# Self attention as a stream of pairs that picks its five scores from PSUM, and a rotary stage with a Silu gate and two sets of score banks

### What is the reference?

```python
# in the first block; x is already normalized, H = 16 heads of 8
q = k = v = split_heads(x)
scores = einsum('bhqd,bhkd->bhqk', q, k) * (1.0 / sqrt(128))
_, idx = top_k(scores, 5)                 # u = ceil(log(65)) = 5
scores = where(mask_of(idx), scores, -inf)
out = merge_heads(einsum('bhqk,bhkd->bhqd', softmax(scores), v))
x = layernorm(x + out @ self_out_w.T + self_out_b, ln1_g, ln1_b)
...
# the fifth block
Q, K, V = proj(wq, bq), proj(wk, bk), proj(wv, bv)
Q, K = rope(Q), rope(K)
scores = einsum('bhqd,bhkd->bhqk', Q, K) / sqrt(8)
pd = sigmoid(x.mean(axis=1) @ wd.T + bd)
log_decay = log(1.0 - exp2(-5.0 - 8.0 * pd))
scores = scores + clip(k_pos - q_pos, 0) * log_decay
out = einsum('bhqk,bhkd->bhqd', softmax(scores), V)
mu, var = mean and variance of each head over its 64 rows and 8 columns
on = ((out - mu) / sqrt(var + 1e-05)) * gamma + beta
return silu(x @ wg.T + bg) * on @ wo.T + bo
```

### What was edited?

Self attention is written like the rotary stage. Its front normalizes and transposes all groups, builds keys masked to four heads (32 partitions each) and values with a column of ones; then pairs follow one another, the scores of even pairs in banks 0 and 1 and those of odd pairs in banks 2 and 3. ScalarE writes the exponential of all scores; MAX8 and MATCH_REPLACE8 read the scores in PSUM; the last three of the eight values found are overwritten with a huge number that matches nothing, and the five matched scores become -1e30. ScalarE takes the exponential of this copy as well, and TensorE transposes the difference, by a product with the identity and one with its negative. The row sums come from the ones. The residual and the bias are added by TensorE, and the gain and bias of LayerNorm by ScalarE after the transpose. The feed-forward stage takes its residual by a product with the transposed copy in place of an addition on VectorE.

In the rotary stage the gate and the decay logits come from one product and a Silu, with the average over rows taken from the logits. Scores fill two banks, in two halves that take turns with other work, and pairs alternate between two sets. The value bias is added to the mixed heads. The inverse root of the head norm is a logarithm and an exponential on ScalarE in place of a power on GpSimd.

```diff
 def self_attention(c):
...
+    N = PAIRS
+    scale = D ** -0.5
+    xn, on = c.o, c.y
+    norms = Norms(c, k, "sa_pre")
...
+    def pe(eng):
+        def scores(i, y):
+            bank = 2 * (i % 2)
+            at = slice(y * 4 * L, (y + 1) * 4 * L)
+            if y == 0:
+                wait_if(eng, s["marked"], i - 1)
+                eng.wait_ge(s["xT"], i // G + 1)
+                eng.wait_ge(s["keys"], 4 * (i // G) + 4)
+            else:
+                eng.wait_ge(s["half"], i + 1)
+            for b in range(2):
+                for x in range(2):
+                    h = slice(HR * (2 * y + x), HR * (2 * y + x) + HR)
+                    mm = eng.matmul(c.ps[b * L:(b + 1) * L, bank + x, at], c.xT[h, i, b * L:(b + 1) * L],
+                                    keys[h, i, b].rearrange("p h q -> p (h q)"), start=True, stop=True)
+            mm.then_inc(s["half" if y == 0 else "scores"], 1)
+        def turn(i):
+            wait_if(eng, s["probs"], i)
+            if i == 0:
+                eng.wait_ge(s["xT"], GROUPS)
+            eng.wait_ge(s["all_exps"], i + 1)
+            eng.wait_ge(s["rest_exps"], i + 1)
+            for n in range(HP):
+                o = c.ps[:, 4 + n // 4, (n % 4) * P:(n % 4 + 1) * P]
+                r = slice(n * P, (n + 1) * P)
+                eng.matmul(o, all_e[:, i % 2, r], c.C("ident"), start=True, stop=False)
+                mm = eng.matmul(o, rest_e[:, i % 2, r], c.C("minus"), start=False, stop=True)
+            mm.then_inc(s["probs_psum"], 1)
...
+        for t in range(LAST):
+            if t + 1 < N:
+                scores(t + 1, 0)
+            if 1 <= t <= N:
+                mix(t - 1)
+            if t + 1 < N:
+                scores(t + 1, 1)
+            if t < N:
+                turn(t)
...
+    def act(eng):
...
+        def all_exps(i):
+            bank = 2 * (i % 2)
+            eng.wait_ge(s["scores"], i + 1)
+            wait_if(eng, s["probs_psum"], i - 1)
+            eng.activation(all_e[:, i % 2, :].rearrange("p (x n) -> p x n", x=2), c.ps[:, bank:bank + 2, :], ACT.Exp,
+                           scale=scale).then_inc(s["all_exps"], 1)
+        def exps(i):
+            eng.wait_ge(s["marked"], i + 1)
+            eng.activation(rest_e[:, i % 2, :], rest_e[:, i % 2, :], ACT.Exp, scale=scale)\
+               .then_inc(s["rest_exps"], 1)
...
+        for g in range(GROUPS):
+            eng.wait_ge(s["turned"], g + 1)
+            eng.activation(grp(c.xT, g), c.ps[:, 4 + g % 2, :], ACT.Copy).then_inc(s["xT"], 1)
+            spread_keys(g)
+            if g == 0:
+                all_exps(0)
+            evict_values(g)
+        for t in range(LAST + 1):
+            if 1 <= t <= N:
+                copy(t - 1)
+            if t + 1 < N:
+                all_exps(t + 1)
...
+    def pool(eng):
...
+        for g in range(GROUPS):
+            eng.wait_ge(s["mean_var"], 4 * g + 4)
+            wait_if(eng, s["normed"], 4 * g)
+            eng.tensor_tensor(var, mv[:, :, 1], c.eps[:].to_broadcast([P, G]), ALU.add).then_inc(s["var"], 1)
+            eng.wait_ge(s["var"], g + 1)
+            eng.tensor_tensor(rstd, var, c.power[:].to_broadcast([P, G]), ALU.pow).then_inc(s["rstd"], 1)
     def dve(eng):
...
+        def held(i, h):
+            bank = 2 * (i % 2)
+            return c.ps[:, bank + h // 8, h % 8 * L:(h % 8 + 1) * L]
+        def top(i):
+            eng.wait_ge(s["all_exps"], i + 1)
+            wait_if(eng, s["marked"], i - 1)
+            for h in range(H):
+                last = eng.max(m8[:, i % 2, h, :], held(i, h))
+            last.then_inc(s["top8"], 1)
+            eng.wait_ge(s["top8"], i + 1)
+            eng.memset(m8[:, i % 2, :, TOPU:8], BIG).then_inc(s["unmatched"], 1)
+        def mark(i):
+            eng.wait_ge(s["unmatched"], i + 1)
+            wait_if(eng, s["probs_psum"], i - 1)
+            settle(c, eng)
+            for h in range(H):
+                last = eng.match_replace(rest_e[:, i % 2, h * L:(h + 1) * L], m8[:, i % 2, h, :], held(i, h), GONE)
+            last.then_inc(s["marked"], 1)
...
+        for t in range(LAST):
+            if t < N:
+                top(t)
+            if 2 <= t < N + 2:
+                divide(t - 2)
+            for g in range(GROUPS):
+                if t == 4 * g + 8:
+                    norm(g)
+            if t < N:
+                mark(t)
+            for g in range(GROUPS):
+                if t == 4 * g + 7:
+                    measure(g)
...
-                eng.matmul(A_(j), oT[:, j, :], c.W("c_out"), start=True, stop=True).then_inc(s["proj"], 1)
+                eng.matmul(A_(j), oT[:, j, :], c.W("c_out"), start=True, stop=False)
+                eng.matmul(A_(j), c.xT[:, g * G + j, :], c.C("ident"), start=False, stop=True).then_inc(s["proj"], 1)
...
                 eng.wait_ge(s["proj"], nth(g, j))
-                eng.tensor_tensor(t[:, j, :], A_(j), c.y[:, g * G + j, :], ALU.add).then_inc(s["added"], 1)
-            for j in range(G):
-                eng.wait_ge(s["added"], nth(g, j))
-                eng.tensor_tensor(t[:, j, :], t[:, j, :], c.R("c_out_b"), ALU.add).then_inc(s["biased"], 1)
...
+        def gates(g):
+            wait_if(eng, s["gate"], g)
+            wait_if(eng, s["decay_z"], g)
+            eng.wait_ge(s["xT"], g + 1)
+            for x in range(2):
+                eng.matmul(c.ps[:, 6 + x, 0:2 * GW], c.C("ident"), gate_bias, start=True, stop=False, skip_group_check=True)
+                for j in range(2):
+                    mm = eng.matmul(c.ps[:, 6 + x, j * GW:(j + 1) * GW], c.xT[:, g * G + 2 * x + j, :],
+                                    c.W("a_wg", 0, GW), start=False, stop=True, skip_group_check=True)
+            mm.then_inc(s["gate_psum"], 1)
+        def decays(g):
+            eng.wait_ge(s["decay_z"], g + 1)
+            eng.matmul(c.ps[:, 5, g * G * H:(g + 1) * G * H], c.C("avg64"), dz[:, g % 2, :], start=True, stop=True)\
+               .then_inc(s["decay_psum"], 1)
...
-            wait_if(eng, s["gate"], g)
-            eng.matmul(c.ps[:, 7, :], c.C("ident"), four(c.R("a_bg")), start=True, stop=False, skip_group_check=True)
-            for j in range(G):
-                mm = eng.matmul(c.ps[:, 7, j * D:(j + 1) * D], c.xT[:, g * G + j, :], c.W("a_wg"), start=False, stop=True,
-                                skip_group_check=True)
-            mm.then_inc(s["gate_psum"], 1)
-            eng.wait_ge(s["mean"], g + 1)
-            for j in range(G):
-                o = c.ps[:, 6, (g * G + j) * H:(g * G + j + 1) * H]
-                eng.matmul(o, c.C("ident"), c.R("a_bd"), start=True, stop=False)
-                mm = eng.matmul(o, xm[:, g % 2, j * P:(j + 1) * P], c.W("a_wd"), start=False, stop=True)
-            mm.then_inc(s["decay_psum"], 1)
+            if g == 0:
+                decays(GROUPS - 1)
+                eng.wait_ge(s["gate"], GROUPS)
+            values(g)
+        def scores(i, y):
+            bank = 2 * (i % 2)
+            at = slice(y * 4 * L, (y + 1) * 4 * L)
+            if y == 0:
+                wait_if(eng, s["shifted"], i - 1)
+                eng.wait_ge(s["dist"], 2 * i + 2)
+                eng.wait_ge(s["rotated"], i // G + 1)
+                eng.wait_ge(s["keys"], 4 * (i // G) + 4)
+                if i == 0:
+                    eng.wait_ge(s["rot_b"], 2 * GROUPS)
+            else:
+                eng.wait_ge(s["half"], i + 1)
             for x in range(2):
-                values(g, x)
-
-        def scores(i):
-            wait_if(eng, s["shifted"], i)
-            eng.wait_ge(s["dist"], 2 * i + 2)
-            eng.wait_ge(s["rotated"], i // G + 1)
-            eng.wait_ge(s["keys"], 4 * (i // G) + 4)
-            if i == 0:
-                eng.wait_ge(s["rot_b"], 2 * GROUPS)
-            for r in range(4):
-                eng.matmul(c.ps[:, r, 0:4 * L], c.C("ident"), dd[:, i % 2, r * 4 * L:(r + 1) * 4 * L], start=True, stop=False,
-                           skip_group_check=True)
+                r = 2 * y + x
+                eng.matmul(c.ps[:, bank + x, at], c.C("ident"), dd[:, i % 2, r * 4 * L:(r + 1) * 4 * L], start=True,
+                           stop=False, skip_group_check=True)
             for b in range(2):
-                for r in range(4):
-                    h = slice(HR * r, HR * r + HR)
-                    mm = eng.matmul(c.ps[b * L:(b + 1) * L, r, 0:4 * L], qT[h, i, b * L:(b + 1) * L],
+                for x in range(2):
+                    h = slice(HR * (2 * y + x), HR * (2 * y + x) + HR)
+                    mm = eng.matmul(c.ps[b * L:(b + 1) * L, bank + x, at], qT[h, i, b * L:(b + 1) * L],
                                     keys[h, i, b].rearrange("p h q -> p (h q)"), start=False, stop=True,
                                     skip_group_check=True)
-            mm.then_inc(s["scores"], 1)
+            mm.then_inc(s["half" if y == 0 else "scores"], 1)
...
-        scores(0)
+        scores(0, 0)
+        scores(0, 1)
```

(238 more changed lines are left out.)

111 lines of the change are left out of this document (46 added, 65 removed).

### What did one profiled run look like?

The page is one execution under the profiler, slowest core; times in us unless marked ns, Lnnn a source line. Parts: engine busy times, 40 slices in busy tenths (PEclk is TensorE's granted clock), DMA queues, the critical chain, the costliest instruction groups (busy, mean ns, idle before and its releaser), DMA issues. The chain is left out here.

```text
span 4030.9 us, 75884 instructions
## 1 busy us (share of the span) xinstructions
PE 3555.6 (88%) x30351; PEld 2513.6 (62%) x30542; DVE 2216.9 (55%) x6758; ACT 1697.8 (42%) x2434; POOL 892.2 (22%) x709
## 2 busy tenths in 40 slices
PE   3459999999994796999999999999999999647999
PEld 2335666656652664777777777777777776434555
DVE  5757777777774443555555555555555555443333
ACT  2325666666654223444444444444444443311222
POOL 3343333333420002211222212221122210241000
PEclk7668999999996687999999999999999999978999
DMA  1013333333310002011101111011110000001000
GB/s 49 1 28 74 75 74 80 72 76 82 70 41 0 2 22 68 19 38 38 38 24 33 38 38 38 24 34 38 38 38 29 28 27 1 1 1 66 1 1 11
DMA packets 95088, 146.18 MB, mean 36 GB/s; under 512 B 14960, under 2 KB 72336, under 8 KB 93840
## 3 DMA queue, kind: packets, MB, share of 16 engines
q1 hardware_dynamic: 94736, 141.31, 12.9%
HBM read 100.85 MB, written 1.05 MB: 25 GB/s over the span
## 5 line engine op out<-in xcount | busy, mean ns | idle before, releaser
L1781 DVE CUSTOM_DVE_ANT_0 arena<-banks,arena 128x1024 f32<-128x1024 f32 (+1 forms) x512 | 505.5, 987 | 815.7 <-issue 815.5
L1704 PE MATMUL banks<-arena 128*128 128x256 f32 (+1 forms) x3328 | 776.4, 382 | 0.6 <-ACT arena L1855 0.6
L1704 PEld LDWEIGHTS banks<-arena 128*128 128x128 f32 (+1 forms) x3328 | 609.2, 189 | 100.6 <-issue 22.7
L923 DVE TENSOR_REDUCE arena<-banks 128x1 f32<-128x512 f32 (+1 forms) x896 | 529.2, 627 | 190.3 <-PE banks L808 185.1
L1020 ACT ACTIVATE arena<-banks 128x1024 f32<-128x1024 f32 (+1 forms) x448 | 425.0, 964 | 317.1 <-PE banks L829 314.3
L1850 ACT ACTIVATE arena<-arena 128x1601 f32<-128x1601 f32 x256 | 417.4, 1631 | 334.1 <-DVE arena L1787 334.1
L1689 PE MATMUL banks<-consts,arena 128*128 128x128 f32 (+1 forms) x3328 | 456.5, 275 | 6.1 <-ACT arena L1850 3.4
L1689 PEld LDWEIGHTS banks<-consts,arena 128*128 128x128 f32 (+1 forms) x3328 | 369.9, 141 | 42.4 <-issue 5.3
L1860 ACT ACTIVATE arena<-banks 128x512 f32<-128x512 f32 x256 | 153.7, 600 | 556.4 <-PE banks L1689 556.4
L1676 PE MATMUL banks<-arena 128*128 128x512 bf16 (+1 forms) x1024 | 339.8, 332 | 12.0 <-POOL arena L1653 6.0
L1675 PE MATMUL banks<-arena 128*128 128x512 bf16 (+1 forms) x911 | 298.7, 328 | 2.1 <-DVE arena L1781 0.4
(11 more groups left out here) (310 smaller groups left out, 5422.9 us busy)
## 6 DMA issues: line engine op xcount, KB each, us to landing
arena<-in_ctxT SPq DMA_DIRECT2D x64, 800.5 KB, 5.8
arena<-arena SPq DMA_DIRECT2D x768, 50.0 KB, 2.2
arena<-in_ctx SPq DMA_DIRECT2D x32, 768.0 KB
arena<-in_mask SPq DMA_DIRECT2D x32, 200.1 KB, 6.2
arena<-in_m2w SPq DMA_DIRECT2D x3, 2048.0 KB, 12.0
arena<-in_xw SPq DMA_DIRECT2D x1, 2048.0 KB, 7.5
weights<-in_weights SPq DMA_DIRECT2D x1, 1917.0 KB, 7.7
rows<-in_rows SPq DMA_DIRECT2D x1, 1040.0 KB, 9.7
```

Source lines behind the costliest of these rows:

```text
L923: eng.tensor_reduce(o, s, AX, ALU.max).then_inc(a_max, 1)
L1704: mm = eng.matmul(c.ps[:, 7, 0:2 * P], ctxn[0:w, b, kt * D:(kt + 1) * D], pt[0:w, p % 2, kt, :], start=kt == 0, stop=kt == KT - 1)
L1781: eng.tensor_tensor_reduce(out=sm[:, g % 4, a:z], in0=src, in1=hide[:, g // T % 2, a:z], scale=1.0, scalar=-BIG, op0=ALU.add, op1=ALU.max, ...
```

### What were the times without the change?

| what | us |
|---|---|
| median of three launches | 4033.78 |
| the profiled launch | 4032.65 |
| its span in the trace | 4030.9 |
| PE busy | 3555.6 (88%) |
| DVE busy | 2216.9 (55%) |
| ACT busy | 1697.8 (42%) |
| POOL busy | 892.2 (22%) |

### What was predicted before the run?

The prediction took VectorE to set the pace in self attention, and TensorE or VectorE in the rotary pairs. 4034 - 80 (self attention) - 78 (rotary stage) gave about 3876 us, taken as 3880 for friction; range 3835 to 3925.

### What happened to the run time?

Faster: a run takes 2.7% less time than it did.

The changed kernel takes 3926.8 us (median of four, 3924.76 to 3927.01) against 4033.6: ratio 0.9734, 95% interval 0.9717 to 0.9751. That is 107 us less where 154 were forecast. The traces place it: cross attention starts at 236.4 us in place of 269.9, and the rotary stage's last addition at 3539.8 in place of 3648.2. The rotary stage met its forecast; self attention gave less than half of its own.

What follows compares the result with a forecast made beforehand.

Steps and rivals of the forecast that it cites:

- the total of the rotary stage: Rotary stage: fewer waits, faster pairs and a shorter front together save about 78 us.
- the cost of each search operation: Self attention, VectorE: MAX8 34.8 us and MATCH_REPLACE8 50.6 us in all, taken from the kernel before.
- The pace of the new self attention: Self attention: streamed pairs at 8 to 8.5 us each, sixteen in about 133 us, stage ending near 190.
- VectorE's searches as the limit: Self attention: VectorE sets the pace; MAX8, MATCH_REPLACE8 and its loads take 106 us, 6.6 a pair.
- the loop through both exponentials: Self attention: loop through both exponentials and the turn's sixteen products, about as long as VectorE's work, 8 to 8.5 us a pair.
- division and norm: Self attention, VectorE: the division and the norm add about 1.4 us a pair to the searches.
- the loads of MATCH_REPLACE8: Self attention, VectorE: 20.3 us of loads, added to the search times within the 106 us.
- The fear of the other side: Searches from PSUM cost 154 us more, rotary stage gains nothing at a falling clock: about 4100 us; chance of slower 0.03.
- the powers and the waits ahead of two of them: Rotary stage: replacing four GpSimd powers of 10.53 us saves some 29 us, and the 7.84 us waits about 16 more.
- 15 to 20 for the pairs: Rotary stage: two sets of banks bring a steady pair from 6.75 to 5.4 to 6 us, saving 15 to 20.
- 20 for the front: Rotary stage front, four groups of 15.3 us: loses averaging, small decay products and reciprocals, about 20 us.
- The rest is unchanged: Everything outside self attention and the rotary stage: no change in time, so both stages' savings reach the end.

### Why was the prediction wrong in its size?

The forecast was faster, 3880 us with a range of 3835 to 3925; the kernel took 3926.8. The direction, the total of the rotary stage and the cost of each search operation held. The pace of the new self attention failed: it was set not by VectorE but by a ring through ScalarE's order of instructions.

**Self attention was said to end near 190 us, 80 earlier: it ended at 236.4, 33.5 earlier.** The forecast took 8 to 8.5 us a pair, with VectorE's searches as the limit and "the loop through both exponentials" as about as long. The limit was not VectorE: a plain pair keeps it busy for 5.9 us only. The forecast had 8.0: 6.6 for the searches and 1.4 for division and norm. Of the 6.6, 1.3 are the loads of MATCH_REPLACE8, which run under the replacements (the sixteen loads and replacements of a pair take 3.3 us together, 74.01 to 77.28). The loop was mis-sized: 10.44 us between plain pairs and 11.09 on average with those that carry a LayerNorm. Over the 14 measured intervals that is 14 x (11.09 - 8.3) = 39 of the 46 us missing in the stage, 9 of them in the pairs with a LayerNorm; the rest lies in its front and tail.

**The main cause is the order of two instructions on ScalarE.** The program puts the exponential of the next pair's scores ahead of that of this pair's marked scores. The first waits for scores, which wait for the mix, the copy and the turn of the pair before, so everything runs in a ring once in each pair, while marks lie ready for 4.3 us. The forecast had a loop of 8 to 8.5 us here and did not follow it through ScalarE's order. With the two exponentials exchanged, and nothing else, cross attention began at 202.8 us in place of 236.4, a pair took 8.85 us, and the kernel came to 3891.12 us. This gives back 33.6 of the 46 us, perhaps part of it through the clock, which was 0.86 to 0.90 in place of 0.80 to 0.83. A plain pair then took 8.04 to 8.58 us, as long as forecast, but as a ring through both exponentials and VectorE, which was busy for 5.91 of 8.05 us: that the number of the forecast comes out there is luck in part. The Trainium skill's page "PSUM — Partial Sum Buffer", section "Engine vs sequencer instructions", calls ScalarE's queue strictly first in, first out; the trace agrees, an exponential whose data was ready stood for 4.3 us behind one whose data wasn't.

**The second cause is the clock in that ring.** The forecast didn't price the turn's sixteen products at a low clock. TensorE waits 2.18 us for the exponential, and in a pair read closely (82.75 to 88.19) the granted clock is then 0.53 over the first 3.35 us of the turn, which takes 5.4 us. Eight idle products in that wait brought the clock to 1.00 from 100 us on, a turn to 3.8 us (96.91 to 100.75) and the stage's end to 209.1 us. The cost counts only because the turn is in the ring: with the order mended as well, the same idle products moved the stage's end only from 202.8 to 200.0. The two causes therefore overlap, and both edits together give back 36.4 of the 46 us; the other 10 were not followed.

**The fear of the other side did not come true.** It was that 64-element searches cost 0.3 us more each from PSUM, a figure that no run bears out, and that the rotary stage's clock falls. A mean MAX8 took 217 ns against 213 from SBUF, MATCH_REPLACE8 218 against 211, and VectorE was idle for 73.9 us ahead of them. The clock of the rotary stage was 0.97 and 0.93 from 3400 to 3500 us and fell to 0.63 only at its end.

**The rotary stage was said to save about 78 us and saved 77, in part by luck.** From its last input statistics to its last addition it took 251.9 us (3396.3 to 3648.2) and now takes 174.5 (3365.3 to 3539.8). The four powers of 10.53 us on GpSimd are gone; a logarithm and an exponential with their two table loads take 3.2 us in their place. A steady pair went from 6.75 to 5.2 us, now all on TensorE (two halves of scores 3.1, turn 1.0, mix 1.0); 5.4 to 6 was said. The front gave 19.5 of the 20 us forecast. The terms of the forecast, 29 and 16 for the powers and the waits ahead of two of them, 15 to 20 for the pairs and 20 for the front, add up to 80 to 85 and not to 78. Measured, the pairs gave about 25 (sixteen times 1.55), more than forecast, and what is left for the powers and waits is about 33 by subtraction, less than 45: the errors cancel. With the old self attention and the new rotary stage the kernel took 3947.79 us, 81.5 below the kernel before.

**"The rest is unchanged" held only roughly.** Of the 33.5 us gained at the end of self attention 31 were left at the start of the rotary stage. From the last addition of the rotary stage to the end the trace runs for 385.0 us in place of 382.7, so 2.3 us were given back there: the first expert product started 20.2 us after the addition (20.0 before), and what followed was 2.1 us longer. These steps were not tested.

### What carries over to other kernels?

Before pricing a software pipeline, write the order of each engine's instructions for one round and follow every ring through it: a ring that closes through an engine's program order costs its whole length in each round, whatever the engines' busy shares are (here 10.44 us a pair with VectorE busy for 5.9). Do not add the busy times of instructions that run under each other. Put an instruction whose data is ready ahead of one that waits for the far side of the ring. Shortening TensorE's work in a ring that idles can be paid back by its clock; mend the wait first, then look again at the clock.

### What did the runs show of the hardware that was not expected?

- Taking work from TensorE lowered its clock: with eight products a turn in place of sixteen the granted clock stood at 0.50 from 60 to 100 us, and a pair got 1.0 us shorter on average, a plain pair at 0.50 only 0.44, where an estimate from the turn of 5.4 us, half of it left out, gives 2.7. Adding eight idle products raised it to 1.00 from 100 us on and made the pair 1.7 us shorter.
- In the rotary stage the eight small score products of a pair in four row groups took 0.62 us; split in two halves with two row groups each they take 0.59 us a half, 1.18 in all. By these figures the split costs about 9 us over sixteen pairs; that it pays for itself, as a half can start before the pair ahead has been read, was not tried by itself.
